# Attention and quantized feed-forward on eight cores: row sums copied from PSUM by ScalarE, reciprocals in SBUF one group later

**Profiler page.** The page is one execution under the profiler, slowest core; times in us unless marked ns, Lnnn a source line. Parts: engine busy times, 40 slices in busy tenths (PEclk is TensorE's granted clock), DMA queues, the critical chain, the costliest instruction groups (busy, mean ns, idle before and its releaser), DMA issues. The chain is left out here.

```text
span 4054.8 us, 59113 instructions; the slowest of 8 cores (4017.7 to 4054.8 us)
## 1 busy us (share of the span) xinstructions
PE 3871.8 (95%) x21472; PEld 1730.2 (43%) x21504; DVE 2295.3 (57%) x3211; ACT 1361.7 (34%) x1854; POOL 479.9 (12%) x316
## 2 busy tenths in 40 slices
PE   7999999999899999999999679999999999999998
PEld 4444443444354443444443224444444444444443
DVE  5444676764845466664579735555554445544444
ACT  2344343433335532345434312222222222222221
POOL 0121223211202122222122200000000000000000
PEclk9999999999999998899999769999999999999999
DMA  8232333320623345354355452222222222222211
GB/s 194 73 97 74 77 84 74 88 53 29 154 53 108 91 94 112 75 105 126 89 100 122 109 172 56 53 57 58 58 58 58 58 58 58 55 58 58 58 37 40
DMA packets 608207, 327.18 MB, mean 81 GB/s; under 512 B 509616, under 2 KB 567472, under 8 KB 607408
## 3 DMA queue, kind: packets, MB, share of 16 engines
q1 hardware_dynamic: 607920, 323.39, 33.1%
HBM read 193.30 MB, written 46.14 MB: 59 GB/s over the span
## 5 line engine op out<-in xcount | busy, mean ns | idle before, releaser
L774 DVE TENSOR_TENSOR acc<-acc,p 128x1024 f32<-128x1024 f32 x512 | 709.4, 1385 | 324.8 <-ACT p L701 235.5
L633 PE MATMUL psum<-p,vbuf 128*64 128x512 f32 x2560 | 633.7, 617 | 0.9 <-DVE rs L786 0.9
L701 ACT ACTIVATE p<-psum,negC 128x1024 f32<-128x1024 f32 x448 | 478.9, 1112 | 224.0 <-PE psum L608 152.8
L1024 PE MATMUL psum<-wg,xqT 128*128 128x512 fp8e4 x2048 | 488.9, 382 | 22.0 <-DMA xqT<-xq 21.9
L608 PE MATMUL psum<-q,k 64*128 64x512 bf16 x3840 | 486.2, 383 | 15.2 <-DVE q L757 5.1
L1024 PE MATMUL psum<-wu,xqT 128*128 128x512 fp8e4 x2048 | 488.6, 382 | 0.0
L1037 PE MATMUL psum<-wd,hqT 128*128 128x512 fp8e4 x2048 | 449.7, 380 | 7.4 <-DMA hqT<-hq 7.4
L1190 DVE TENSOR_TENSOR h<-psum,gts 128x512 f32<-128x512 f32 x256 | 176.9, 691 | 462.9 <-ACT gts L1072 236.1
L572 PE MATMUL psum<-wv,XT 128*128 128x256 bf16 x3072 | 367.7, 280 | 49.9 <-DVE rs L780 28.3
L589 PE MATMUL psum<-XT,wq 128*128 128x512 bf16 x1536 | 352.0, 387 | 21.7 <-DVE rs L780 21.6
L1006 PE MATMUL psum<-wr,o 128*128 128x512 bf16 x1504 | 341.4, 388 | 32.0 <-DMA o<-otl_sc 22.2
(11 more groups left out here) (97 smaller groups left out, 2942.8 us busy)
## 6 DMA issues: line engine op xcount, KB each, us to landing
pw<-Wg SPq DMA_DIRECT2D x64, 512.0 KB, 3.9
pw<-Wu SPq DMA_DIRECT2D x64, 512.0 KB, 4.1
pw<-Wd SPq DMA_DIRECT2D x64, 512.0 KB, 4.2
xs<-x SPq DMA_DIRECT2D x32, 512.0 KB, 4.2
z<-x SPq DMA_DIRECT2D x32, 512.0 KB, 4.8
y<-z SPq DMA_DIRECT2D x32, 512.0 KB, 2.8
wst<-Wv SPq DMA_DIRECT2D x16, 512.0 KB, 6.9
wst<-Wk SPq DMA_DIRECT2D x16, 512.0 KB, 6.1
```

Source lines behind the costliest of these rows:

```text
L633: ins = eng.matmul(k.bank[4 + n % 2][hp, :], vbuf[(u // 2) % 2][:, col:col + 64], ring[T % RING][:, h * 512:(h + 1) * 512], start=kc == 0, ...
L701: eng.activation(ring[T % RING], both, AF.Exp, bias=k.negC, scale=0.125).then_inc(t["exp"], 1)
L774: eng.tensor_tensor(a, a, ring[T % RING], ALU.add).then_inc(t["acc"], 1)
L1024: ins = eng.matmul(k.bank[2 * (ot % 2) + bk], xqT[i % 2][:, dh * 128:(dh + 1) * 128], w[:, (ot * DC + dh) * 512:(ot * DC + dh + 1) * 512], ...
```

**Starting point.**

| | before |
|---|---|
| time, median of 3 runs | 4027.45 us (lowest 4027.1) |
| profiled execution, time | 4056.28 us |
| profiled execution, span of its slowest core | 4054.8 us |
| TensorE (PE) busy | 3871.8 us, 95% of the span |
| VectorE (DVE) busy | 2295.3 us, 57% |
| ScalarE (ACT) busy | 1361.7 us, 34% |
| GpSimd (POOL) busy | 479.9 us, 12% |
| last multiply of attention (L786) starts at | 2308.4 us |
| L774, VectorE's add to the accumulator, 128x1024 | 512 times, mean 1.385 us, 709.4 us in all |
| L645, the ones-matmuls | 256 records, 72.2 us in all |

**Task.**

```python
q = (x @ Wq).reshape(b, s, HEADS, HEAD_DIM)   # k and v likewise
scores = SCALE * jnp.einsum('bqhd,bkhd->bhqk', q, k)
scores = scores + MASK_PENALTY * causal
attn = jax.nn.softmax(scores, axis=-1)
out = jnp.einsum('bhqk,bkhd->bqhd', attn, v).reshape(b, s, HEADS * HEAD_DIM)
x = layernorm(x + out @ Wr)
x = layernorm(x + bitlinear(silu(bitlinear(x, w_gate)) * bitlinear(x, w_up), w_down))
```

**Modification.** The row sums of a block are copied from bank 6 to `rs` in SBUF by ScalarE (`keep_sums`), at the head of the group behind the one in which the block's sums are taken. Bank 6 is free with that copy, no more with the fourth reciprocal. The reciprocals are taken in place in `rs`, in the group of the multiply, which stands behind them and behind the group's second add. On TensorE the ones-matmuls stand behind the group's products with v, no more before them.

```diff
--- before.py
+++ after.py
@@ -102,7 +102,7 @@
     ev = Sems(nc)
     for n in ("const", "fill", "dve",
               "xsplit", "wcold", "wsplit", "vproj", "vevac", "qkproj", "qkhi", "qklo",
-              "score", "exp", "acc", "av", "sum", "rec", "onf", "ogh", "ogl",
+              "score", "exp", "acc", "av", "sum", "sumsb", "rec", "onf", "ogh", "ogl",
               "pacc", "pout", "pin", "puse", "pter", "ptr", "pcast",
               "wrsplit", "wrp", "z", "sq", "var", "sd", "y1", "xq", "xqt",
               "g", "u", "silu", "hc", "hq", "hqt", "dn", "z2", "sq2", "var2",
@@ -646,7 +646,7 @@
                                      acc[n % 2][:, h * 512:(h + 1) * 512],
                                      start=True, stop=True)
                 ins.then_inc(t["sum"], 1)
-                free[6] = (t["rec"], 4 * n + 4)
+                free[6] = (t["sumsb"], n + 1)
 
             for u in range(NU):
                 for g in range(20):
@@ -654,11 +654,11 @@
                         project(item, 7 - i % 2)
                     scores(u, 2 * g)
                     scores(u, 2 * g + 1)
-                    if ended(u, g) >= 0:
-                        sums(ended(u, g))
                     if 40 * u + g:
                         av(40 * u + 2 * g - 2)
                         av(40 * u + 2 * g - 1)
+                    if ended(u, g) >= 0:
+                        sums(ended(u, g))
             av(40 * NU - 2)
             av(40 * NU - 1)
             sums(4 * NU - 1)
@@ -684,8 +684,15 @@
                     eng.activation(dst[:, c * 512:(c + 1) * 512], k.bank[b], AF.Copy
                                    ).then_inc(t["qkhi"], 1)
 
+            def keep_sums(n):
+                q.wait_ge(t["ogl"], n)
+                q.wait_ge(t["sum"], n + 1)
+                eng.activation(rs, k.bank[6], AF.Copy).then_inc(t["sumsb"], 1)
+
             for u in range(NU):
                 for g in range(20):
+                    if g and ended(u, g - 1) >= 0:
+                        keep_sums(ended(u, g - 1))
                     for i, item in enumerate(PROJ[(u, g)]):
                         evacuate(item, 7 - i % 2)
                     for j in (2 * g, 2 * g + 1):
@@ -709,6 +716,7 @@
                                            AF.Exp, bias=k.negC, scale=0.125
                                            ).then_inc(t["exp"], 1)
                     pump(gens[u // 8], prep_steps(u, g))
+            keep_sums(4 * NU - 1)
 
 
         def vector_body(eng):
@@ -775,11 +783,9 @@
                                       ).then_inc(t["acc"], 1)
 
             def reciprocal(n, c):
-                q.wait_ge(t["ogl"], n)
-                q.wait_ge(t["sum"], n + 1)
-                eng.reciprocal(rs[:, c * 128:(c + 1) * 128],
-                               k.bank[6][:, c * 128:(c + 1) * 128]
-                               ).then_inc(t["rec"], 1)
+                q.wait_ge(t["sumsb"], n + 1)
+                piece = rs[:, c * 128:(c + 1) * 128]
+                eng.reciprocal(piece, piece).then_inc(t["rec"], 1)
 
             def multiply(n):
                 q.wait_ge(t["rec"], 4 * n + 4)
@@ -801,17 +807,16 @@
                             split_x(XSPLIT[(u, g, i)])
                         if i < len(PROJ[(u, g)]):
                             low(PROJ[(u, g)][i], 7 - i % 2)
-                    n, m = ended(u, g), ended2(u, g)
+                    m = ended2(u, g)
                     add(40 * u + 2 * g)
-                    if n >= 0:
-                        reciprocal(n, 0)
-                        reciprocal(n, 1)
                     if m >= 0:
+                        reciprocal(m, 0)
+                        reciprocal(m, 1)
+                    add(40 * u + 2 * g + 1)
+                    if m >= 0:
+                        reciprocal(m, 2)
+                        reciprocal(m, 3)
                         multiply(m)
-                    add(40 * u + 2 * g + 1)
-                    if n >= 0:
-                        reciprocal(n, 2)
-                        reciprocal(n, 3)
                     pump(gens[u // 8], prep_steps(u, g))
             for c in range(4):
                 reciprocal(4 * NU - 1, c)
```

**Effect.** The edit saved 0.62% of the run time.

| | before | after |
|---|---|---|
| ratio after to before, 95% interval | | 0.9938 [0.9921, 0.9955] |
| times that the ratio rests on | 4025.3 to 4029.89 us | 4000.94 to 4005.84 us |
| span of the profiled execution, slowest core | 4054.8 us | 4000.1 us |
| spans of all eight cores | 4017.7 to 4054.8 us | 3983.7 to 4000.1 us |
| attention ends on core 5 (first matmul with Wr) | 2307.8 us | 2281.3 us |

The kernel became 0.6% faster, 0.0062 x 4027 = 25 us. The median over the five runs first taken of after, 4336.72 us, is not used: in three of them the cores of a die ran for long at a lower granted clock, which every kernel here does in some of its runs, and all times in this document are of runs without that.

A forecast was written before the change was run, and what follows sets the result against it. The prediction took attention to be bound by TensorE, whose program runs almost without a gap, so its waits are time. Sum: 4027 - 50 - 13 + 34 + 3 = about 4001 us, 8 in 10 between 3965 and 4036.

The forecast's parts named there:

- Projections get about 50 us back: Bank 6 in attention: ScalarE's copy frees it before the second projection, returning nearly all of 28.3 + 21.6 us of waits.
- The ones-matmuls behind a product pair get 13 us back: TensorE in attention: a 1.94 us product pair ahead of the sums shortens their 22.3 us accumulator wait by up to 13 us.
- The first product of group 3 waits 2.4 us for the late multiply in 14 units, 34 us given back: Group 3 on TensorE: the multiply now stands behind four reciprocals and an add; about 2.4 us per unit, +34 us.
- That wait is real time: TensorE in attention runs almost without a gap, so waits are time; earlier reciprocals were forecast to remove 27 us.
- VectorE's backlog costs some 3 us: Group 8 in attention: VectorE's backlog now falls behind the projections there, which may cost some 3 us more.
- The way to a slower time: Groups 8 to 10: late VectorE makes ScalarE's exponentials wait for ring buffers, 3 us in 16 units, +48, 4046 us.

**Why the prediction was right, and which of its terms were not.**

The main cause of the 25 us is the one forecast: the PSUM bank of the row sums, which projections share, is freed by ScalarE's copy right behind the ones-matmuls, no more by VectorE's fourth reciprocal. On a core with the same mean clock in both kernels, TensorE waited 58.8 us for those reciprocals before and not at all after. What shows the cause is a pair of kernels that differ by the copy alone, both with the reciprocals at the head of VectorE's group: without it TensorE waits 91.5 us for the bank and the kernel takes 4085 to 4112 us, with it there is no such wait and it takes 3959 to 3980 us. Point by point:

- *Projections get about 50 us back.* Right: 56.2 us of their waits on that core, and 2.6 us of the ones-matmuls' own, went to nothing. The copy takes 0.60 us, and ScalarE was already waiting for the ones-matmuls before 54 of the 64 copies. VectorE is behind TensorE: with the reciprocals taken straight from the bank, at the head of its group, it began them 5.7 us after the ones-matmuls in the block examined.
- *The ones-matmuls behind a product pair get 13 us back.* The row came out (25.7 to 12.0 us), but the move itself saved nothing: it lengthens the new wait of the next point by about as much. In the sum the term is right only together with that one; as the worth of the move it is wrong. With the ones-matmuls put back ahead of the products, the accumulator's wait rose to 22.8 us, the first product's wait for the multiply fell from about 40 to 26.7 us, and the kernel took the same 4002 us. Their move alone, in the kernel before, took 12.6 us from the accumulator's wait, added 12.6 us to the waits for the bank (56.2 to 68.8 us on core 5) and gained nothing (ratio 1.0032 [0.9982, 1.0082]).
- *The first product of group 3 waits 2.4 us for the late multiply in 14 units, 34 us given back.* Right in place and mechanism: 14 waits, twelve of them 2.25 us, 41.1 us in all on the slowest core. Two are longer than forecast (6.12 and 8.00 us). In the 8.00 us one, the last unit, no projection lets VectorE catch up: its reciprocals start 2.6 us after TensorE had its scores done.
- *That wait is real time.* Confirmed, and it was priced too low. With the reciprocals ahead of the projections' low parts it fell by 24.2 us, and attention ended 37.8 us earlier (3959 us); TensorE's busy time for the same matmuls fell by 15.3 us with it. That is what the prediction left out: after most of these waits TensorE's granted clock falls for a few microseconds, to 0.58 over the stretch shown, and a product pair of 1.94 us takes 3.23 us. By this a wait of 2.25 us costs 37.8 / 24.2 x 2.25 = about 3.5 us, an estimate from those two numbers, which hold every other difference of the two kernels too.
- *VectorE's backlog costs some 3 us.* Low: the scores' wait for exponentials rose from 7.5 to 15.7 us, in three units, where ScalarE waited for VectorE's adds to free ring buffers. The way to a slower time, 48 us from such a backlog in each of 16 units, did not come about.

So the mechanism was right, and that the sum, 4001 us, met the 4000.94 to 4005.84 us so closely is partly luck. On core 5 the gain at the bank was some 9 us larger than taken, the costs were 4 us (multiply) and 5 us (exponentials) larger, and two small waits of 5.9 us and 4.1 us less of waiting for x had no term. The clock had none either: TensorE's busy time up to the end of attention hardly changed (2165.4 and 2164.3 us), so that what the clock had cost behind the old waits it cost again behind the new ones.

That reciprocals hold a bank so long fits the Trainium skill, "VectorE: DVE Perf Modes", section "First, the fixed hardware budget": a reciprocal is an iterated divide with a repeat count of 8. The trace agrees in kind: 0.897 us for 128 elements is 7.0 ns each, the multiply's 0.69 us for 512 is 1.35 ns each, a fifth.

**What to carry to other kernels.**

When a PSUM bank is shared, let the engine whose queue is level with TensorE's empty it, with the shortest instruction that does, and do the long arithmetic from SBUF; a reader that is only "first in its group" may still be many microseconds behind (5.7 us where VectorE took the reciprocals straight from the bank, and 3.4 us more for the four). How much of this a short copy on the late engine would have saved was not run. When the long part is moved, look for the next reader of its result: here the multiply came to hold the other bank, and moving the reciprocals under the projections was worth more (about 40 us) than the change itself. Waits that follow each other on one engine are not added up as savings: removing the first may only lengthen the second.

**What the runs showed of the hardware.**

A short idle time of TensorE can cost more than its length. The changed kernel has twelve waits of 2.25 us on its slowest core. Of the eleven pairs of products behind them that are recorded whole five took 3.18 to 3.63 us, one 2.77 us and five the usual 1.94 us; the granted clock fell behind seven of the twelve and stayed at 1.00 behind five. In the seven it went to 0.50 for about 3 us, beginning between the end of the wait and 1 us later (0.5 us later in the stretch shown). Behind a wait of 4.08 us for the bank (no copy, reciprocals at the head of VectorE's group) it was 0.50, the lower level of 1.2 GHz, from 829 to 834 us. Behind shorter waits it did not show: with the ones-matmuls ahead of the products the same twelve waits were 1.24 us long on core 5, and all twelve pairs took 1.94 us, as did all eleven behind waits of 0.38 us with the copy and the reciprocals at the head. The Trainium skill, "TensorE: Matmul & The Clock Gate", section "HAM oscillation — how this bites in real kernels", tells of a kernel in which TensorE waits for DMA, the clock is throttled in the wait, and the matmuls behind it start at the lower clock. The wait of 4.08 us agrees (the clock was 0.50 before TensorE went on, at 828 to 829 us); behind the waits of 2.25 us the clock mostly fell only when TensorE was at work again. Why five of twelve waits of the same length cost no clock stays open.
